# A DLRM tower on 8 cores: a factor of the pair products goes through PSUM, and loads, gathers and warm-up products move

## The chip, the cores and the metric

One Trainium2 chip, all 8 NeuronCores, the same program on each. A core has TensorE (PE, with its weight loads PEld), VectorE (DVE), ScalarE (ACT), GpSimd (POOL), SyncE (SP) and 16 DMA engines. A batch of 512 samples is split into 64 samples a core; there is no traffic between the cores. The metric is the device time of the slowest core, in microseconds (us), as the median of several runs.

## What is computed

39 embedding tables give 39 rows of 16 numbers for each sample. Three layers of a compressed interaction network follow, each a bilinear form of the embedding rows with the layer before, and then a small MLP:

```python
def _cin_layer(X0, Xi, W, b):
    H = W.shape[0]
    F0_, Fi = (X0.shape[1], Xi.shape[1])
    Wr = W.reshape(H, F0_, Fi)
    return jnp.einsum('hjk,bjd,bkd->bhd', Wr, X0, Xi) + b[None, :, None]
...
e = jnp.stack([tbl_0[ids[:, 0]], ..., tbl_38[ids[:, 38]]], axis=1)   # (512, 39, 16)
z = concat over the three layers of Xi.sum(axis=2)                   # (512, 384)
h = jnp.concatenate([z, dense_ctx], axis=1)
h = jnp.maximum(h @ W_top1 + b_top1, 0.0)
h = jnp.maximum(h @ W_top2 + b_top2, 0.0)
y = h @ W_top3
```

Everything is fp32.

## The kernel before

**Tiles.** The 64 samples of a core are 8 tiles of 8 samples; with 16 embedding columns that makes 128 (sample, column) rows, one for each partition.

**Layer 0** needs for each tile the products of all pairs of fields, 20 shifts by 39 fields, padded to 7 chunks of 117 pairs. For tiles 0 and 1 (the "singles") VectorE makes them with pairs along the free dimension (`pair_products`, L590), PE transposes them (`turn_pairs`, L713) and ScalarE copies them out (`copy_quad`, L480). For tiles 2 to 7 the gathered rows go to DRAM (`lay_rows`, L332), come back in pair order as two factors, `pair_first` (L351) and `pair_second` (L355, it lies in the old `w0_raw`), and one VectorE multiplication of 117 x 896 elements makes `quad` (`row_products`, L602, the instruction is L606). Seven matmuls by `w0_sum` (L737) then give x1 of the tile.

**Layer 1** is 10 chunks a tile of up to 4 fields: three matmuls (L755, L756, L759: high by high, low by high, high by low) leave a chunk in one of 5 PSUM banks. Some chunks are weighed by the embedding column and summed on VectorE (`sums`, L641), the others are weighed on ScalarE (`products`, L502) and summed on GpSimd (`sum_products`, L410 and L415; `finish_x2`, L427 and L434). Layer 2 is folded into small products (`form_g2`, L772, and `z3_terms`, L790), and the tail after tile 7 is the MLP.

**What sets the order.** Everything is in program order by hand, engine by engine: loops over tile t and chunk c, and tables that say at which (t, c) a step stands. The layer 0 products of tile t + 1 lie between the chunks of tile t: the 7 matmuls L737 in three parts from c = 4 on (c = 5 in tile 1), and `row_products` at the place that `PRODUCTS_AT` (L111) names. PE waits there for `quad`, and stops with all that stands behind.

**Queues.** POOL issues the 24 gathers (three a tile, L384) between its sums, one at a time, by `GATHER_STEPS` (L134): gathers 12 to 15 in its sums of tile 0, 16 to 18 in tile 1, 19 to 21 in tile 2, 22 and 23 in tile 3. Tile t needs gathers 3t to 3t + 2. SP's queue then runs, for each tile from 2 on, in this order: wait for its three gathers, three writes of the rows to DRAM (L336, L339), wait for them, one load for the stack (L364), one load of the first factor (L351) and three of the second (L355). ScalarE's queue loads W2 in five pieces of two chunks (L494) where `W2_AT` (L114) says.

**Unit products.** Before and between the first steps PE multiplies a unit matrix (`keep_warm`, L800): 18 before the first gather is in, 3 between the three parts of x0, 4 and 1 behind (`WARM`, L130, `WARM_BETWEEN`, L131). Each shows as two pieces in the trace.

**The low parts of W1** (`w1_low`, L574) are subtractions on VectorE, one a chunk; chunk c of tile 0 waits for its own on PE. `pair_products(1)` stands behind `w1_low(7)` at c = 3 of tile 0.

## Time and profile before

| what | value |
|---|---|
| median of 3 runs | 118.1 us (116.09 to 119.43) |
| the profiled execution's own time | 116.66 us |
| its slowest core (core 1), first to last instruction | 115.1 us |
| spans of the 8 cores | 110.0 to 115.1 us |
| PE busy | 100.3 us (87%) |
| DVE busy | 76.8 us (67%) |
| POOL busy | 73.8 us (64%) |
| ACT busy | 56.8 us (49%) |
| DMA moved | 11.16 MB, 97 GB/s on the mean |

The profile is of one execution. The page is of the slowest core, and the trace has all eight. "Idle before" is the time in which an engine had nothing running ahead of an instruction, with what ended it. `PEclk` is the clock that PE was granted as a share of 2.4 GHz; in the page's row it is in tenths, 9 being full. Rows called SPq, ACTq or POOLq are DMA issues, not the transfers.

### The profile page before, as it was taken

The page shows a single profiled execution, that of the slowest core. Times are in us where ns is not written, and L with a number is a line of the kernel's source. Part 1 is how long each engine was busy: PE and PEld are TensorE (multiplying, and loading weights), DVE is VectorE, ACT ScalarE, POOL GpSimd, SP SyncE. Part 2 cuts the span into 40 slices and gives each one's busy share as a digit, 9 for nine tenths or more (in the row PEclk, how much of TensorE's full clock was granted, in tenths as well). Part 3 has the DMA queues.
Part 4 walks back from the last instruction along what each step waited for, and adds up shares of the span by engine and source line. Part 5 has one row for each costly group of instructions (what it writes and reads, how often), then busy time and mean ns, then how long its engine had stood idle before and what let it go on. Part 6 is the DMA issues. An engine that isn't in the chain of part 4 may idle for free.

```text
span 115.1 us, 2755 instructions; the slowest of 8 cores (110.0 to 115.1 us)
## 1 busy us (share of the span) xinstructions
PE 100.3 (87%) x699; PEld 84.9 (74%) x699; DVE 76.8 (67%) x245; ACT 56.8 (49%) x192; POOL 73.8 (64%) x79
## 2 busy tenths in 40 slices
PE   0397997959994999999999299999999999999980
PEld 0397985838773886888886288888888887888860
DVE  0005377999799999699883883897891787861011
ACT  0413265987433158746397505764991457600120
POOL 1588108988998899899889880885885078540000
PEclk9999999999999999999999958999999999996798
DMA  1695879111623825827566034259400000000000
GB/s 20 125 259 127 195 202 309 35 19 14 164 24 83 254 36 99 245 42 191 174 154 185 12 94 96 60 125 329 184 6 0 3 0 6 0 0 6 0 0 0
DMA packets 13371, 11.16 MB, mean 97 GB/s; under 512 B 4502, under 2 KB 11176, under 8 KB 13357
## 3 DMA queue, kind: packets, MB, share of 16 engines
q1 hardware_dynamic: 11869, 8.27, 26.9%
q10 hardware_dynamic: 720, 2.56, 7.8%
q0 software_dynamic: 768, 0.16, 1.9%
q8 instruction: 6, 0.10, 0.4%
q14 instruction: 8, 0.07, 0.2%
HBM read 10.80 MB, written 0.18 MB: 95 GB/s over the span
## 4 chain that ended last, share of the span: by engine, by line
PE 53%; DMA 22%; issue 9%; DVE 7%; POOL 4%; SPq 2%; ACT 1%; DVEq 0%; POOLq 0%; ACTq 0%
DMA emb<-in_table_dram,row_of 12%; PE ps L755 9%; PE ps L759 9%; PE ps L756 9%; PE ps L737 8%; PE ps L790 5%; DMA w_raw<-x_rows 5%; DMA x_rows<-emb 4%; DVE acc L641 3%; PE ps L802 2%; POOL partial L410 2%; PE ps L720 2%; PE ps L772 2%; DMA index_raw<-in_index_dram 2%; DVE quad L606 1%
## 5 line engine op out<-in xcount | busy, mean ns | idle before, releaser
L641 DVE SCALAR_TENSOR_TENSOR acc<-ps,x,acc 128x128 f32<-128x128 f32 x177 | 48.7, 341 | 4.9 <-PE ps L759 4.2
L502 ACT ACTIVATE prod<-ps,x 128x128 f32<-128x128 f32 x119 | 33.9, 374 | 11.0 <-PE ps L759 10.8
L755 PE MATMUL ps<-w_hi,x_hi 128*128 128x512 f32 x80 | 35.2, 441 | 0.9 <-ACT x_hi L489 0.9
L384 POOL DMA_INDIRECT emb<-in_table_dram,row_of x24 | 26.1, 1088 | 11.4 <-ACT quad L483 5.4
L759 PE MATMUL ps<-w_hi,x_lo 128*128 128x512 f32 x80 | 31.4, 393 | 0.0
L756 PE MATMUL ps<-w_lo,x_hi 128*128 128x512 f32 x80 | 31.2, 390 | 0.0
L410 POOL TENSOR_TENSOR partial<-partial,prod 128x512 f32<-128x512 f32 (+1 forms) x14 | 18.4, 1313 | 11.0 <-ACT prod L502 10.2
L737 PEld LDWEIGHTS ps<-quad,w_sum 117*128 117x128 f32 x112 | 16.1, 201 | 7.3 <-issue 6.0
L737 PE MATMUL ps<-quad,w_sum 117*128 117x128 f32 x112 | 17.0, 287 | 4.1 <-DVE quad L606 4.1
L755 PEld LDWEIGHTS ps<-w_hi,x_hi 128*128 128x128 f32 x80 | 15.3, 192 | 4.0 <-issue 1.6
L759 PEld LDWEIGHTS ps<-w_hi,x_lo 128*128 128x128 f32 x80 | 15.2, 189 | 3.2
L756 PEld LDWEIGHTS ps<-w_lo,x_hi 128*128 128x128 f32 x80 | 15.2, 191 | 2.3
L802 PE MATMUL ps<-const_sb 128*128 128x128 f32 x58 | 9.5, 326 | 4.7 <-DMA const_sb<-in_consts_dram 4.7
L802 PEld LDWEIGHTS ps<-const_sb 128*128 128x128 f32 x58 | 8.8, 237 | 4.6 <-issue 4.6
L606 DVE TENSOR_TENSOR quad<-w_raw,pair_first 117x896 f32<-117x896 f32 x6 | 8.9, 1484 | 2.5 <-DMA w_raw<-x_rows 2.5
L410 POOL TENSOR_TENSOR partial<-prod 128x512 f32<-128x512 f32 x8 | 10.3, 1285 | 0.0
L489 ACT ACTIVATE x_hi<-ps,col_sb 128x128 fp32r<-128x128 f32 x8 | 2.9, 368 | 13.2 <-PE ps L737 13.2
L415 POOL TENSOR_TENSOR partial<-partial 128x256 f32<-128x256 f32 x8 | 8.2, 1031 | 0.9
L459 ACT ACTIVATE w_hi<-w_raw 128x512 fp32r<-128x512 f32 (+1 forms) x10 | 6.0, 627 | 4.2 <-DMA w_raw<-in_w_dram 4.2
L576 DVE TENSOR_TENSOR w_lo<-w_raw,w_hi 128x512 fp32r<-128x512 f32 (+1 forms) x10 | 7.0, 713 | 0.8 <-ACT w_hi L459 0.7
L477 ACT ACTIVATE spread<-x,const_sb 128x78 f32<-128x78 f32 x24 | 7.3, 371 | 0.1
L650 DVE TENSOR_TENSOR w_sum<-w_raw 117x896 f32<-117x896 f32 x1 | 1.1, 1092 | 8.7 <-DMA w_raw<-in_w_dram 8.7
(66 smaller groups left out, 82.8 us busy)
## 6 DMA issues: line engine op xcount, KB each, us to landing
w_raw<-x_rows SPq DMA_DIRECT2D x18, 136.5 KB
w_raw<-in_w_dram SPq DMA_DIRECT2D x9, 256.0 KB, 5.3
w_sb<-in_w_dram ACTq DMA_DIRECT2D x4, 512.0 KB, 5.1
w_raw<-in_w_dram SPq DMA_DIRECT2D x1, 819.0 KB
wt<-in_wt_dram SPq DMA_DIRECT2D x1, 768.0 KB, 5.9
wt<-in_wt_dram SPq DMA_DIRECT2D x1, 512.0 KB, 6.4
w_sb<-in_w_dram ACTq DMA_DIRECT2D x1, 448.0 KB, 6.2
emb<-in_table_dram,row_of POOLq DMA_INDIRECT x24, 3.2
```

The source lines that it names most:

```text
L384: nc.gpsimd.indirect_dma_start(emb[:, g, :], None, table, bass.IndirectOffsetOnAxis(row_of[:, g:g + 1], 0)).then_inc(s_field[t][n] if t < ...
L410: nc.gpsimd.tensor_tensor(into[:, 0:w], prod[:, t % 2, 0, 0:w] if k == 1 else into[:, 0:w], prod[:, t % 2, k, 0:w], ALU.add).then_inc(s_pa ...
L415: nc.gpsimd.tensor_tensor(into[:, 0:2 * H], into[:, 0:2 * H], into[:, 2 * H:4 * H], ALU.add).then_inc(s_partial, 1)
L477: nc.scalar.activation(spread[:, a:b, n, 0:F], x0[:, a:b, 0:F], ACT.Copy, scale=tile_mask[:, n:n + 1]).then_inc(s_spread_group, 1)
L502: nc.scalar.activation(prod[:, t % 2, k, x * H:(x + 1) * H], v(t * CHUNKS + c)[:, x * H:(x + 1) * H], ACT.Copy, scale=x0[:, t, j:j + 1]).t ...
L606: nc.vector.tensor_tensor(quad[:, t % 2, :].rearrange("q (c p) -> q c p", p=P), pair_second[:, t % 2, :].rearrange("q (c p) -> q c p", p=P ...
L641: nc.vector.scalar_tensor_tensor(out=into, in0=term, scalar=weight, in1=b1_row[:, :] if k == 0 else into, op0=ALU.mult, op1=ALU.add).then_ ...
L737: ins = nc.tensor.matmul(x1_ps[t], w0_sum[:, c * H:(c + 1) * H], quad[:, t % 2, c * P:(c + 1) * P], start=(c == 0), stop=(c == PAIR_CHUNKS ...
L755: nc.tensor.matmul(out, x1_hi[:, t, :], w1_hi[:, chunk_cols(c)], start=True, stop=False)
L756: nc.tensor.matmul(out, x1_hi[:, t, :], w1_lo[:, chunk_cols(c)], start=False, stop=False)
L759: nc.tensor.matmul(out, x1_lo[:, t, :], w1_hi[:, chunk_cols(c)], start=False, stop=True).then_inc(s_v, 1)
L802: nc.tensor.matmul(idle_ps, ident, ident, start=True, stop=True)
```

## The change

Five edits:

1. `pair_first` is no longer an SBUF tile with two slots but the first 128 columns of PSUM bank 5 (`quad_ps[1]`). The DMA L351 lands in a new SBUF tile `first_rows`, and ScalarE copies that to PSUM ahead of each `row_products` (`copy_first`). The multiplication then has one operand in SBUF and one in PSUM. Three waits for `s_quad_rows` on PE guard the bank.
2. `W2_AT`: the five W2 loads stand at (1, 3), (1, 6), (1, 9), (2, 2), (2, 5) and no more at (1, 6), (2, 3), (2, 9), (3, 3), (3, 9).
3. `GATHER_STEPS`: tile 0 issues five gathers (12 to 16), tile 1 has 17 to 19, tile 2 has 20 to 22, tile 3 has 23.
4. `pair_products(1)` stands ahead of `w1_low(7)`.
5. `WARM` goes from 18 to 16 and `WARM_BETWEEN` from 3 to 2.

```diff
-W2_AT = {(1, 6): 0, (2, 3): 2, (2, 9): 4, (3, 3): 6, (3, 9): 8}
+W2_AT = {(1, 3): 0, (1, 6): 2, (1, 9): 4, (2, 2): 6, (2, 5): 8}
...
-WARM = [18, 4, 1, 0]
-WARM_BETWEEN = 3
+WARM = [16, 4, 1, 0]
+WARM_BETWEEN = 2
...
-GATHER_STEPS = [GATHERS_HELD, 16, 19, 22, NGATHER]
+GATHER_STEPS = [GATHERS_HELD, 17, 20, 23, NGATHER]
...
-        pair_first = sb("pair_first", [PAIR_ROWS, 2, P])
+        first_rows = sb("first_rows", [PAIR_ROWS, 2, P])
...
+        pair_first = quad_ps[1][0:PAIR_ROWS, 0:P]
...
-                sp.dma_start(pair_first[:, t % 2, :], first).then_inc(s_pairs[t - SINGLES], 16)
+                sp.dma_start(first_rows[:, t % 2, :], first).then_inc(s_first_rows[t - SINGLES], 16)
...
+            def copy_first(t):
+                act.wait_ge(s_first_rows[t - SINGLES], 16)
+                if t > SINGLES:
+                    act.wait_ge(s_quad_rows, t - SINGLES)
+                nc.scalar.activation(pair_first, first_rows[:, t % 2, :], ACT.Copy).then_inc(s_first, 1)
...
+                    if (t, c) in PRODUCTS_AT:
+                        copy_first(PRODUCTS_AT[t, c])
...
-                dve.wait_ge(s_pairs[t - SINGLES], 16 * (CHUNK_DELTAS + 1))
+                dve.wait_ge(s_pairs[t - SINGLES], 16 * CHUNK_DELTAS)
+                dve.wait_ge(s_first, t - SINGLES + 1)
                 dve.wait_ge(s_x1_ps, t - 1)
...
-                    pair_first[:, t % 2, :].unsqueeze(1).broadcast_to([PAIR_ROWS, PAIR_CHUNKS, P]),
+                    pair_first.unsqueeze(1).broadcast_to([PAIR_ROWS, PAIR_CHUNKS, P]),
...
+                    if c == PAIR_PRODUCTS_AT and t + 1 < SINGLES:
+                        pair_products(t + 1)
                     if t == 0 and c + LO_FIRST < CHUNKS:
                         w1_low(c + LO_FIRST)
                     if c == SPREAD_EMB_AT and t + 1 < SINGLES:
                         spread_emb(t + 1)
-                    if c == PAIR_PRODUCTS_AT and t + 1 < SINGLES:
-                        pair_products(t + 1)
```

How the order of the instructions moves, at three places. VectorE in tile 0, chunks 2 to 4, before and then after (`w_lo` are the low parts of W1, `quad_t` the pair products of tile 1):

```order
L576 TENSOR_TENSOR w_lo<-w_raw,w_hi 128x512 x2
L641 SCALAR_TENSOR_TENSOR acc<-ps,x,acc 128x128 x4
L576 TENSOR_TENSOR w_lo<-w_raw,w_hi 128x512
L598 TENSOR_TENSOR quad_t<-ps,x 128x468
L598 TENSOR_TENSOR quad_t<-ps,x 128x312
L576 TENSOR_TENSOR w_lo<-w_raw,w_hi 128x512
```

```order
L588 TENSOR_TENSOR w_lo<-w_raw,w_hi 128x512 x2
L654 SCALAR_TENSOR_TENSOR acc<-ps,x,acc 128x128 x4
L610 TENSOR_TENSOR quad_t<-ps,x 128x468
L610 TENSOR_TENSOR quad_t<-ps,x 128x312
L588 TENSOR_TENSOR w_lo<-w_raw,w_hi 128x512 x2
```

The two pair products go ahead of one low part. GpSimd from the last sums of tile 0 on, before and after (the DMAs are gathers 15, 16 and 17, and after the change 15, 16, 17 and 18):

```order
L384 DMA emb<-in_table_dram,row_of 104x16
L410 TENSOR_TENSOR partial<-partial,prod 128x512 [waits s_partial,s_mul]
L410 TENSOR_TENSOR partial<-partial,prod 128x384 [waits s_partial,s_mul]
L415 TENSOR_TENSOR partial<-partial 128x256 [waits s_partial]
L427 TENSOR_TENSOR partial<-partial,acc 128x256 [waits s_partial,s_sum]
L434 TENSOR_TENSOR x<-partial 128x128 [waits s_partial]
L392 TENSOR_TENSOR spread<-const_sb,x 128x8x39 [waits s_x0,s_ready]
L410 TENSOR_TENSOR partial<-prod 128x512 [waits s_mul]
L384 DMA emb<-in_table_dram,row_of 104x16
L410 TENSOR_TENSOR partial<-partial,prod 128x512 [waits s_partial,s_mul]
L384 DMA emb<-in_table_dram,row_of 104x16
```

```order
L388 DMA emb<-in_table_dram,row_of 104x16
L414 TENSOR_TENSOR partial<-partial,prod 128x512 [waits s_partial,s_mul]
L388 DMA emb<-in_table_dram,row_of 104x16
L414 TENSOR_TENSOR partial<-partial,prod 128x384 [waits s_partial,s_mul]
L419 TENSOR_TENSOR partial<-partial 128x256 [waits s_partial]
L431 TENSOR_TENSOR partial<-partial,acc 128x256 [waits s_partial,s_sum]
L438 TENSOR_TENSOR x<-partial 128x128 [waits s_partial]
L396 TENSOR_TENSOR spread<-const_sb,x 128x8x39 [waits s_x0,s_ready]
L414 TENSOR_TENSOR partial<-prod 128x512 [waits s_mul]
L388 DMA emb<-in_table_dram,row_of 104x16
L414 TENSOR_TENSOR partial<-partial,prod 128x512 [waits s_partial,s_mul]
L388 DMA emb<-in_table_dram,row_of 104x16
```

One gather moves into tile 0, and gather 17, the last of tile 5, stands where gather 16 stood. ScalarE in tile 2, before and after (`w_sb` is W2; `ps<-first_rows` is the new copy):

```order
L477 ACTIVATE spread<-x,const_sb 128x2x39
L508 ACTIVATE g_flat<-ps 128x40x8
L477 ACTIVATE spread<-x,const_sb 128x2x39
L502 ACTIVATE prod<-ps,x 128x128 x4
L477 ACTIVATE spread<-x,const_sb 128x2x39
L494 DMA w_sb<-in_w_dram 128x1024
L477 ACTIVATE spread<-x,const_sb 128x2x39 x2
L502 ACTIVATE prod<-ps,x 128x128 x4
```

```order
L504 DMA w_sb<-in_w_dram 128x1024
L487 ACTIVATE spread<-x,const_sb 128x2x39
L479 ACTIVATE ps<-first_rows 117x128
L518 ACTIVATE g_flat<-ps 128x40x8
L487 ACTIVATE spread<-x,const_sb 128x2x39
L512 ACTIVATE prod<-ps,x 128x128 x4
L504 DMA w_sb<-in_w_dram 128x1024
L487 ACTIVATE spread<-x,const_sb 128x2x39 x3
L512 ACTIVATE prod<-ps,x 128x128 x4
L504 DMA w_sb<-in_w_dram 128x896
```

The last W2 load leaves ScalarE in the middle of tile 2 and no more at the end of tile 3, and the copy stands ahead of the products of chunk 2.

## Rows read from the trace of the kernel before

**Rows 1.** The eight cores: span and mean granted clock of each.

```profile
core 1: 115.1 us, clock 0.968
...
core 5: 111.8 us, clock 0.982
core 6: 114.5 us, clock 0.953
```

**Rows 2.** Waits of core 1: in total, times, longest.

```profile
PE ps L737 <- DVE quad L606: 4.1, 3, 2.3
```

**Rows 3.** Core 1 in time, tiles 4 and 5: start, duration, [idle before].

```profile
63.82 1.52 DVE L606 TENSOR_TENSOR quad<-w_raw,pair_first 117x896 f32<-117x896 f32 x1 [2.50 <-DMA w_raw<-x_rows]
...
65.48 0.91 PE L737 MATMUL ps<-quad,w_sum 117*128 117x128 f32 x6 [2.26 <-DVE quad L606]
```

**Rows 4.** Chain of core 1 from 60 us on: start, duration.

```profile
66.62 0.30 PE ps L756
...
69.06 0.43 PE ps L759
...
70.27 0.24 PE ps L755
```

**Rows 5.** Core 6 in time: VectorE in tile 1, PE in tile 4.

```profile
34.44 1.18 DVE L606 TENSOR_TENSOR quad<-w_raw,pair_first 117x896 f32<-117x896 f32 x1
...
64.91 0.91 PE L737 MATMUL ps<-quad,w_sum 117*128 117x128 f32 x6 [2.22 <-DVE quad L606]
```

**Rows 6.** Core 1 in time, all engines and queues, up to the pairs of tile 5.

```profile
35.45 1.61 POOL L410 TENSOR_TENSOR partial<-partial,prod 128x384 f32<-128x384 f32 x1 [0.20 <-POOL partial L410]
...
41.59 1.02 POOL L384 DMA_INDIRECT emb<-in_table_dram,row_of  x1 [0.18 <-POOL partial L410]
...
44.12 1.74 POOL L384 DMA_INDIRECT emb<-in_table_dram,row_of  x1 [0.18 <-POOL partial L410]
...
50.74 0.30 SPq L336 DMA_DIRECT2D x_rows<-emb  x1
...
52.39 1.49 DVE L606 TENSOR_TENSOR quad<-w_raw,pair_first 117x896 f32<-117x896 f32 x1
...
55.79 0.30 SPq L364 DMA_DIRECT2D x_stack<-x_rows  x1
...
56.96 1.51 SPq L355 DMA_DIRECT2D w_raw<-x_rows  x3
...
58.88 0.33 ACTq L494 DMA_DIRECT2D w_sb<-in_w_dram  x1
```

**Rows 7.** Core 1 in time, tile 1: VectorE and PE.

```profile
33.55 2.65 DVE L606 TENSOR_TENSOR quad<-w_raw,pair_first 117x896 f32<-117x896 f32 x1
...
36.35 0.91 PE L737 MATMUL ps<-quad,w_sum 117*128 117x128 f32 x6 [1.58 <-DVE quad L606]
```

**Rows 8.** VectorE of core 1 by shape: count, busy us, mean ns.

```profile
L598 DVE TENSOR_TENSOR quad_t<-ps,x 128x312 f32<-128x312 f32 x2 | 0.9, 472 | 0.0
...
L576 DVE TENSOR_TENSOR w_lo<-w_raw,w_hi 128x384 fp32r<-128x384 f32 x1 | 0.5, 543 | 0.0
```

**Rows 9.** Page: ScalarE products (busy, mean ns, idle before); gathers (us to landing).

```profile
L502 ACT ACTIVATE prod<-ps,x 128x128 f32<-128x128 f32 x119 | 33.9, 374 | 11.0 <-PE ps L759 10.8
...
emb<-in_table_dram,row_of POOLq DMA_INDIRECT x24, 3.2
```

**Rows 10.** Core 1 in time, start of the kernel and tile 0.

```profile
12.60 0.91 PE L802 MATMUL ps<-const_sb 128*128 128x128 f32 x6
...
24.33 0.68 DVE L576 TENSOR_TENSOR w_lo<-w_raw,w_hi 128x512 fp32r<-128x512 f32 x1
...
25.71 0.99 PE L720 MATMUL ps<-const_sb,quad_t 128*117 128x128 f32 x7 [1.31 <-DVE quad_t L598]
```

**Rows 11.** Core 1, stretches of 1 us: length, busy PE, PEld, DVE, ACT, POOL (with counts), PEclk, DMA share, GB/s.

```profile
42.00:43.00 1.00, 1.00 (x6) 0.75 (x5) 1.00 (x5) 0.09 (x1) 0.97 (x2) 1.00 0.06 16
...
67.00:68.00 1.00, 1.00 (x6) 0.91 (x5) 1.00 (x5) 0.00 (x0) 0.93 (x2) 0.50 0.16 39
```

More of the change, by code:

```diff
@@ L294, in bass_dlrm @@
         s_quad_rows = sem("s_quad_rows")
+        s_first_rows = [sem(f"s_first_rows{t}") for t in range(SINGLES, TILES)]
+        s_first = sem("s_first")
         s_stack = [sem(f"s_stack{group}") for group in range(GROUPS)]
@@ L710, in form_group @@
                 pe.wait_ge(s_stack[group], 16 * GROUP)
+                pe.wait_ge(s_quad_rows, group * GROUP + 1)
                 nc.tensor.transpose(x0_ps, x0_stack[:, group, :], ident[0:GROUP_ROWS, 0:GROUP_ROWS]).then_inc(s_x0_ps, 1)
@@ L826, in _ @@
                         pe.wait_ge(s_x0, x0_done(TILES - 1))
+                        pe.wait_ge(s_quad_rows, TILES - SINGLES)
                         z3_terms(0, range(F))
```

## Prediction

> **What bounds the kernel now.** I read the cores first, since the metric is the slowest one. They do not agree: core 1 needs 115.1 us, core 6 114.5 us, core 5 111.8 us [rows 1], and the fastest 110.0 us (the table of times). So 3 to 5 us of the metric belong to something that only some cores have. The list of waits names it on core 1: PE stood 4.1 us in 3 waits before a layer 0 matmul (L737) for VectorE's `quad`, the longest 2.3 us [rows 2]. In time, the long one is in tile 4: VectorE is idle for 2.50 us until the pair rows of tile 5 land, starts L606 at 63.82, and PE goes on at 65.48 after 2.26 us of nothing [rows 3]. Core 6 shows the same wait, 2.22 us [rows 5]; core 5 has none in tile 4. The wait has an after-effect: the granted clock reads 0.50 in 67 to 68 us, that is 1.2 GHz in place of 2.4 [rows 11], and a 512-column matmul of the chain takes 0.43 us where the next one at full clock takes 0.24 [rows 4]. Between 66.62 and 70.27 that costs 3.65 x (1 - 0.24/0.43) = 1.6 us.
>
> Upstream of the wait, gather 17 (the last of tile 5) is issued at 44.12, SP starts the row writes at 50.74, they are through at 55.79, the pair loads go out until 58.47, and VectorE has them at 63.82 [rows 6, 3]. That is a chain of POOL's issue order and DMA time, not of arithmetic.
>
> The other losses are in tiles 0 and 1. L606 of tile 2's pairs takes 2.65 us on core 1, and PE idles 1.58 us for it [rows 7]; on core 6 the same instruction takes 1.18 us [rows 5]. On core 1 it lies beside a GpSimd addition that itself takes 1.61 us [rows 6].
>
> **The change part by part.**
>
> *PSUM factor.* Six L606 with two SBUF operands become six with one in SBUF and one in PSUM. The trace has both kinds at other sizes: 312 columns with a PSUM operand take 472 ns, 384 columns with two SBUF operands 543 ns [rows 8]. The difference, 71 ns for 72 columns, is one column per ns, so the PSUM operand costs nothing that shows. From 472 ns, 896 columns give 0.47 + 584 x 0.001 = 1.06 us; core 6's 1.18 is the upper bound with two SBUF operands and little in its way. The page "SBUF — State Buffer" of the Trainium skill, section "Who interferes with whom", says that a VectorE instruction with two SBUF inputs competes with GpSimd's reads and one with a single SBUF input does not; by it L606 takes its 1.06 us every time, and were it not so here, up to 2.65 us and the 1.58 us wait would stay. The page "VectorE: DVE Perf Modes" (the section on the TRN2 errata) speaks against the edit: it gives a PSUM source 120 cycles of fixed cost and an SBUF source 58, which would be 0.06 us more for each L606. Rows 8 show no such step.
>
> In tile 1, L606 ends 1.6 us sooner, and PE's wait of 1.58 us goes; PE then runs into nothing, as its own pieces before it are done at 34.8. I take 1.6 for core 1. The bounds are 0 (core 6's instruction was short already) and 1.6. The copies on ScalarE are 6 of about 0.37 us [rows 9], 2.2 us on an engine that sat idle 11.0 us before its products alone. What hides them is this idle time; uncovered they would cost 0.4 each. The new wait stands ahead of ScalarE's products of that chunk: behind it are the products, a PSUM bank that PE wants back, POOL's sums, and POOL's gathers. It waits for the first factor, which is issued ahead of the three second ones that L606 awaits anyway. If the rows are late, ScalarE now stops too. From nothing to the length of the wait; I take nothing, since PE is stopped by L606 then anyway. PE's three new waits for `s_quad_rows` stand where the layer 0 matmuls have already waited for a value as high: nothing.
>
> *Gathers.* Gather 16 moves to tile 0, so gather 17 stands where 16 stood, at 41.59 and not 44.12. One more gather in tile 0 costs POOL 1.02 + 0.18 = 1.2 us; it gets back 0.5 at the start (below) and up to 0.6 from the addition of 1.61 us that no longer meets L606 [rows 6]. So gather 17 goes out at about 41.6: 2.5 us earlier. Before, it took 6.6 us to SP's start; the median of the 24 gathers is 3.2 to landing [rows 9]. With a W2 piece beside it I take 5, so that SP starts at 46.5 and not 50.74. Bounds: 44.8 to 48.2.
>
> *W2.* Three of the five loads (one at 58.88 [rows 6]) lay inside the chain from 50.74 to 63.82. Now all are issued before about 46 us. They fall into stretches where DMA has room: its share is 0.06 in 42 to 43 us [rows 11], between the landing of tile 4's rows and the loads that follow. The chain of 13.1 us from SP's start to L606 loses them; I take 0.5 us off, between 0 and 2. So the pair rows of tile 5 are there at 46.5 + 12.6 = 59.1 (56 to 61.3). The same pieces now meet the rows of tiles 4 and 5 between 38 and 50 us. A load of 512 KB on the 16 engines, beside 136 KB in small packets, can push these by 0 to 3 us; tile 4's L606 started at 52.39 with no wait [rows 6], and comes at about 49.8 now. I take nothing here, and this is the edit I trust least.
>
> VectorE will ask for tile 5's pairs at 63.82 - 2.50 - 2.6 = 58.7 (2.6 is what the edits before it save). So 0.3 to 0.4 us of wait is left of 2.3: 2.0 us saved. What is late next is PE itself. A wait this short has not lowered the clock: PE's 1.58 us in tile 1 left it full. So the 1.6 us go too.
>
> *Pair products earlier.* PE waits 1.31 us for `quad_t` of tile 1; the low part ahead of it takes 0.68 us [rows 10]. The first products come 0.6 us sooner, but PE's next chunk needs the low part that was pushed back, done only about 0.1 us before PE wants it. 0.5 us, bounds 0 and 0.7. Core 6 had no such wait.
>
> *Unit products.* Six pieces between two x0 parts take 0.91 us with their tail, 0.13 each in sequence [rows 10]; four are left, twice: 4 x 0.13 = 0.5 us off the chain to x0, as the embedding rows wait there already. The two from the 18 only lengthen an idle stretch of 0.7 us before the first gather is in. Bounds: 0.5 saved, or 2 lost if the clock drops (a rival below).
>
> **The sum**, against the profiled execution: core 1 is 115.1 - 0.5 - 0.5 - 1.6 - 2.0 - 1.6 = 108.9. Core 6: 114.5 - 0.5 - 1.9 - 1.6 = 110.5. Core 5: 111.8 - 0.5 - 0.5 = 110.8. The slowest is now core 5, 110.8, and with the 1.56 us around the span (116.66 - 115.1) 112.4. The median of the runs shown, 118.1, stands 1.4 above the profiled execution; this scatter comes partly from waits that go, so I carry 0.4 of it: **112.8 us**.
>
> **Rivals.**
>
> *A: the wait of tile 4 stays.* PE comes 2.6 us sooner, and the rows must come sooner by that before the first tenth of the wait is gone. If gather 17 still takes 6.6 us beside W2 and the row writes queue behind tile 4's pairs, they come 2.5 us sooner and nothing is gained at the end: core 1 keeps 115.1, and only the scatter differs. For it: both are DMA times, and 6.6 us was measured beside one W2 piece. Against it: three W2 pieces leave the chain. Time 117. Chance 0.14. The page "DMA: Bandwidth & Descriptors", section "Queues, rings and completion order", says that a DMA engine takes turns between queues a packet at a time, which is a reason for the small pair packets to wait behind W2's large ones. No row here separates the two.
>
> *B: the wait moves to tile 3.* W2's pieces between 38 and 46 us delay tile 4's pairs, and tile 5's behind them on SP's queue. VectorE asks 2.6 us earlier than at 52.4. It decides once they land over 2.6 us later than before: then each us is lost in tile 3 and again by tile 4's rows. At 4 us late, 1.4 + 2.3 us of waits and twice the 1.6 us of clock (in place of once) stand against 2.6 saved: 115.1 - 2.6 + 1.4 + 1.6 = 115.5 for the span; where ScalarE is held by its new wait as well and POOL's gathers with it, one such delay more (2.3 + 1.6 + 1.8 of late gather) gives 121.2, with 1.56 around it 122.8: slower than before. For it: gather 17 took 6.6 us in that stretch, so DMA was loaded there already. Against it: L606 of tile 4 stands with no wait [rows 6]. Chance 0.06 for the slow end.
>
> *C: the clock falls at the start.* PE idles 1.4 us before the first x0 part instead of 0.7 and has four products fewer after. One stretch at half clock costs what it cost in tile 4, 1.6 to 2 us: 112.8 + 2 = 114.8. Core 6, at mean clock 0.953 [rows 1], lost more clock than the one stretch explains. Against it: the products that go lay in waits, and what replaces them is the next step sooner, not idleness. Chance 0.08.
>
> *Forecast:* 0.72, within 109.5 to 115.5.
>
> **How the numbers follow.** Faster by over 2% (about what a measurement can tell from no change) means under 115.7. The forecast and C lie there almost whole: 0.79. Within 2%: A and the mild half of B: 0.15. Slower than 120.5: 0.06. The range, 109.5 to 117.3, has all terms at their better bounds below (core 5 with 0.7 less and a gather landing in 3.2 us on all cores, no disturbed core) and A's time above.
>
> **What would show it.** L606 near 1.08 us six times on every core; PE's wait before L737 in tile 1 gone; gather 17 issued near 41.6; the first SP write of tile 5 before 48 us; VectorE idle under 1 us before tile 5's L606 on cores 1 and 6, and no half clock near 67 us; the first L755 0.5 us sooner; `quad_t` wait near 0.7. Wrong would be: an L606 over 1.3 us (the mechanism), VectorE idle before the L606 of tile 3 or 4 (B), over 2 us before that of tile 5 (A), or a half clock in the first 30 us on most cores (C).

## The result, and the profile after

The changed kernel takes 112.09 us (median of 4 runs, 111.33 to 112.67), where the kernel before takes 117.6 us beside it: a ratio of 0.961, 95% interval 0.949 to 0.973. Predicted were 112.8 us and a range of 109.5 to 117.3. The profiled execution took 112.67 us, 2.0 us above its longest span. A program on eight cores has a faster and a slower state, and all ratios use only executions in the faster one, so they are not the quotients of the medians; the profiled executions of the kernel before and of experiments 4, 5 and 7 count as slower ones.

Five cores of the changed kernel (the others have 107.8 to 110.6 us):

```profile
core 1: 110.5 us, clock 0.996
core 2: 110.5 us, clock 0.985
...
core 4: 106.7 us, clock 0.994
core 5: 110.7 us, clock 0.994
core 6: 109.2 us, clock 0.997
```

Core 1 fell from 115.1 to 110.5 us, core 6 from 114.5 to 109.2, core 5 only from 111.8 to 110.7 [rows 1]. The lower ends of the two kernels stand 3.3 us apart (106.7 and 110.0), so the change also gained something on a core that had no long wait.

The functions moved by some lines: L606 is now L619, L737 is L751, L755, L756 and L759 are L769, L770 and L773, L502 is L512, L489 is L499, L494 is L504, L720 is L734, L384 is L388, L410 is L414, L598 is L610, L641 is L654, L711 (the stack's matmul) is L725, L790 is L804; SP's L336 and L339 are L340 and L343, its L351, L355 and L364 are L355, L359 and L368. ScalarE's new copy is L479. Core 1 in time, first VectorE's and PE's rows, then POOL's gather 17 (tile 1), SP's queue and ScalarE's W2 loads (start, duration, then what runs; in brackets the idle time before, and what ended it):

```profile
33.77 1.08 DVE L619 TENSOR_TENSOR quad<-w_raw,ps 117x896 f32<-117x896 f32 x1
...
45.14 1.09 DVE L619 TENSOR_TENSOR quad<-w_raw,ps 117x896 f32<-117x896 f32 x1 [1.95 <-DMA w_raw<-x_rows]
...
62.43 1.08 DVE L619 TENSOR_TENSOR quad<-w_raw,ps 117x896 f32<-117x896 f32 x1
...
24.86 0.99 PE L734 MATMUL ps<-const_sb,quad_t 128*117 128x128 f32 x7 [0.56 <-DVE quad_t L610]
...
35.00 0.91 PE L751 MATMUL ps<-quad,w_sum 117*128 117x128 f32 x6
...
46.37 0.91 PE L751 MATMUL ps<-quad,w_sum 117*128 117x128 f32 x6 [2.32 <-DVE quad L619]
...
41.73 1.02 POOL L388 DMA_INDIRECT emb<-in_table_dram,row_of  x1 [0.17 <-POOL partial L414]
...
35.39 1.66 SPq L359 DMA_DIRECT2D w_raw<-x_rows  x3
37.15 0.80 SPq L340 DMA_DIRECT2D x_rows<-emb  x1
38.00 3.54 SPq L343 DMA_DIRECT2D x_rows<-emb  x2
46.35 0.30 SPq L368 DMA_DIRECT2D x_stack<-x_rows  x1
...
49.13 0.41 SPq L340 DMA_DIRECT2D x_rows<-emb  x1
...
33.18 0.38 ACTq L504 DMA_DIRECT2D w_sb<-in_w_dram  x1
35.22 0.33 ACTq L504 DMA_DIRECT2D w_sb<-in_w_dram  x1
39.75 0.33 ACTq L504 DMA_DIRECT2D w_sb<-in_w_dram  x1
43.29 0.33 ACTq L504 DMA_DIRECT2D w_sb<-in_w_dram  x1
48.18 0.33 ACTq L504 DMA_DIRECT2D w_sb<-in_w_dram  x1
```

Three things are to be seen. The multiplication of the pairs takes 1.08 us in tile 1, where it took 2.65, and PE does not wait for it [rows 7]. The one for tile 5 starts at 62.43 with no wait, where it stood 2.50 us for its rows and started at 63.82 [rows 3]. And there is a new wait that the kernel before did not have: VectorE stands 1.95 us, and PE 2.32 us, for the pairs of tile 3, in tile 2. These pairs are loaded from 35.39 on, with W2 pieces issued at 33.18, 35.22, 39.75 and 43.29 around them. The issue of two row writes of tile 4 then takes 3.54 us, and SP passes their completion only at 46.35, 9.2 us after it began them.

The stretches of core 1 (per engine busy us and instructions, then the granted clock, the DMA share and GB/s):

```profile
core 1: us, PE busy (x) PEld busy (x) DVE busy (x) ACT busy (x) POOL busy (x), PEclk, DMA share, GB/s
...
41.00:44.00 3.00, 3.00 (x14) 2.10 (x12) 2.19 (x9) 1.11 (x6) 2.79 (x3) 1.00 0.88 214
...
67.00:68.00 1.00, 1.00 (x8) 0.87 (x7) 0.14 (x2) 0.51 (x2) 0.14 (x1) 1.00 0.00 0
```

In 41 to 44 us, where I had read room in the kernel before (0.06 in 42 to 43 us [rows 11]), the DMA engines are now busy for 0.88. The half clock at 67 us is gone, 1.00 in place of 0.50.

The wait in tile 2 is on five cores: VectorE stands 1.92 us on core 3, 2.17 on core 5, 2.41 on core 6, and PE 1.09 us on core 7. Cores 0, 2 and 4 have next to none, and core 4 is the one with 106.7 us. A good yardstick for its price is the distance from one L619 to the next, since nearly all the work of a tile lies between: 33.77 to 45.14 is 11.37 us here.

Not all of core 1's fall lies ahead of the tail. Its last pair product starts at 80.78 us, where it started at 83.66: 2.88 of the 4.6 us. The rest comes behind it. The products with W2 in the tail ran at half clock in the kernel before and run at full clock now (core 1, before and then after):

```profile
104.15 4.05 PE L790 MATMUL ps<-w_sb,g_flat 128*32 128x128 f32 x78
```

```profile
101.28 2.38 PE L804 MATMUL ps<-w_sb,g_flat 128*32 128x128 f32 x78
```

From the last pair product to the end core 1 takes 31.4 us before and 29.7 after. The long value stands on cores 1, 2, 6 and 7 before and on core 0 after; the other profiled executions have a half clock in the tail on none to three of their cores. No experiment ties it to the change.

Core 2 has no such wait and is as long all the same. Its rows at the border of tiles 0 and 1:

```profile
30.54 0.37 ACT L499 ACTIVATE x_hi<-ps,col_sb 128x128 fp32r<-128x128 f32 x1 [3.19 <-remote]
...
30.54 1.13 DVE L654 SCALAR_TENSOR_TENSOR acc<-ps,x,acc 128x128 f32<-128x128 f32 x4 [2.47 <-remote]
...
31.16 0.47 PE L769 MATMUL ps<-w_hi,x_hi 128*128 128x512 f32 x1 [2.25 <-issue]
```

```profile
33.00:35.00 2.00, 2.00 (x6) 1.55 (x5) 1.89 (x9) 0.00 (x0) 1.82 (x2) 0.50 0.01 2
```

ScalarE and VectorE stand still together, resume in the same instant, and PE stands 2.25 us behind them; the clock is at 0.50 in 33 to 35 us (the columns of the windows view as above). The profile names no local releaser. The cause isn't known.

### The profile page after: what moved, and what is told of

It is laid out like the page before. It is cut to its first block, busy times and chain, and to the rows that moved or that the text cites. A ratio compares the mean times of both kernels' runs of the same rounds, so it can differ in the third digit from the quotient of the medians.

```text
span 110.5 us, 2766 instructions; the slowest of 8 cores (106.7 to 110.7 us)
## 1 busy us (share of the span) xinstructions
PE 97.6 (88%) x691; PEld 82.5 (75%) x691; DVE 74.2 (67%) x245; ACT 57.7 (52%) x198; POOL 71.1 (64%) x79
## 3 DMA queue, kind: packets, MB, share of 16 engines
q10 hardware_dynamic: 720, 2.56, 7.8%
## 4 chain that ended last, share of the span: by engine, by line
PE 83%; issue 7%; DVE 3%; DMA 3%; ACT 1%; SPq 0%; DVEq 0%; ACTq 0%
PE ps L769 17%; PE ps L773 16%; PE ps L770 16%; PE ps L751 10%; PE ps L816 7%; PE ps L804 4%; PE ps L786 3%; DMA const_sb<-in_consts_dram 3%; PE ps L734 2%; PE ps L713 1%; DVE acc L654 1%; PE ps L794 1%; PE ps L850 1%; PE ps L909 1%; PE ps L899 1%
## 5 line engine op out<-in xcount | busy, mean ns | idle before, releaser
L654 DVE SCALAR_TENSOR_TENSOR acc<-ps,x,acc 128x128 f32<-128x128 f32 x177 | 49.1, 345 | 8.7 <-PE ps L773 5.1
L512 ACT ACTIVATE prod<-ps,x 128x128 f32<-128x128 f32 x119 | 33.8, 371 | 12.9 <-PE ps L773 11.9
L769 PE MATMUL ps<-w_hi,x_hi 128*128 128x512 f32 x80 | 35.5, 443 | 3.1 <-issue 2.3
L388 POOL DMA_INDIRECT emb<-in_table_dram,row_of x24 | 25.7, 1069 | 10.1 <-ACT quad L493 3.8
L773 PE MATMUL ps<-w_hi,x_lo 128*128 128x512 f32 x80 | 31.7, 396 | 0.2 <-issue 0.2
L770 PE MATMUL ps<-w_lo,x_hi 128*128 128x512 f32 x80 | 31.6, 395 | 0.0
L414 POOL TENSOR_TENSOR partial<-partial,prod 128x512 f32<-128x512 f32 (+1 forms) x14 | 17.7, 1267 | 10.9 <-ACT prod L512 10.1
L769 PEld LDWEIGHTS ps<-w_hi,x_hi 128*128 128x128 f32 x80 | 15.5, 194 | 6.5 <-issue 3.9
L773 PEld LDWEIGHTS ps<-w_hi,x_lo 128*128 128x128 f32 x80 | 15.4, 193 | 3.8 <-issue 0.6
L751 PEld LDWEIGHTS ps<-quad,w_sum 117*128 117x128 f32 x112 | 15.4, 191 | 2.7 <-issue 1.2
L770 PEld LDWEIGHTS ps<-w_lo,x_hi 128*128 128x128 f32 x80 | 15.4, 192 | 2.5
L751 PE MATMUL ps<-quad,w_sum 117*128 117x128 f32 x112 | 16.0, 275 | 0.5 <-DVE quad L619 0.5
L816 PE MATMUL ps<-const_sb 128*128 128x128 f32 x50 | 8.5, 334 | 4.7 <-DMA const_sb<-in_consts_dram 4.7
L816 PEld LDWEIGHTS ps<-const_sb 128*128 128x128 f32 x50 | 7.8, 243 | 4.7 <-issue 4.7
L414 POOL TENSOR_TENSOR partial<-prod 128x512 f32<-128x512 f32 x8 | 10.3, 1289 | 1.3 <-ACT prod L512 1.3
L499 ACT ACTIVATE x_hi<-ps,col_sb 128x128 fp32r<-128x128 f32 x8 | 2.9, 366 | 11.1 <-PE ps L751 7.1
L588 DVE TENSOR_TENSOR w_lo<-w_raw,w_hi 128x512 fp32r<-128x512 f32 (+1 forms) x10 | 6.5, 672 | 1.1 <-ACT w_hi L463 1.1
L619 DVE TENSOR_TENSOR quad<-w_raw,ps 117x896 f32<-117x896 f32 x6 | 6.5, 1080 | 0.2 <-issue 0.2
L419 POOL TENSOR_TENSOR partial<-partial 128x256 f32<-128x256 f32 x8 | 5.9, 736 | 0.9
```

Of the source, the lines that this page charges most:

```text
L388: nc.gpsimd.indirect_dma_start(emb[:, g, :], None, table, bass.IndirectOffsetOnAxis(row_of[:, g:g + 1], 0)).then_inc(s_field[t][n] if t < ...
L414: nc.gpsimd.tensor_tensor(into[:, 0:w], prod[:, t % 2, 0, 0:w] if k == 1 else into[:, 0:w], prod[:, t % 2, k, 0:w], ALU.add).then_inc(s_pa ...
L512: nc.scalar.activation(prod[:, t % 2, k, x * H:(x + 1) * H], v(t * CHUNKS + c)[:, x * H:(x + 1) * H], ACT.Copy, scale=x0[:, t, j:j + 1]).t ...
L588: nc.vector.tensor_tensor(w1_lo[:, chunk_cols(c)], w_raw[:, chunk_cols(c)], w1_hi[:, chunk_cols(c)].bitcast(F32), ALU.subtract).then_inc(s ...
L619: nc.vector.tensor_tensor(quad[:, t % 2, :].rearrange("q (c p) -> q c p", p=P), pair_second[:, t % 2, :].rearrange("q (c p) -> q c p", p=P ...
L654: nc.vector.scalar_tensor_tensor(out=into, in0=term, scalar=weight, in1=b1_row[:, :] if k == 0 else into, op0=ALU.mult, op1=ALU.add).then_ ...
```

## The experiments

The theory after the result: the PSUM factor and the front edits gain what was forecast; W2's early pieces cost the new wait; and earlier gathers together with them remove tile 5's wait. The rivals: the new wait has nothing to do with W2; the wait of tile 5 goes without W2's move, or without the gathers' as well; the pair product is short because of the time at which ScalarE copies, and not because of where its factor lies. Each ratio is to the kernel before on the same chip, with its 95% interval; kernels named as "same chip" can be compared directly. All variants compute the full output. Each was profiled once, so what is said of its waits rests on the eight cores of one execution.

**1. The changed kernel again**, as the yardstick of the first chip.

> The changed kernel once more, as the yardstick for the runs beside it: 112.1 us, 0.96 of the kernel before. On about half of the cores VectorE idles about 2 us before the pair product of tile 3 (in tile 2), on none before that of tile 5. Both theories expect this.

113.63 us, 0.984 (0.980 to 0.988). The gain is 1.6%, not 3.9%: the intervals don't overlap. VectorE stands over 1 us for the pairs of tile 3 on two cores only, 1.91 us on core 1 and 1.27 on core 0, where about half of the cores were expected; core 1 stands 1.00 us more for those of tile 4. The longest core, core 3 with 111.4 us, has neither. It was late from the start: PE stood 1.51 us ahead of the first part of x0, and the clock then fell to 0.50 in 14 to 17 us. From that part to the first L769 it needs 7.60 us, core 2 of the same execution 6.48 (10.88 to 17.36). Later PE stands for the stack load of tile 2, in a stretch in which the DMA share is 1.03 (39 to 41 us).

```profile
12.45 0.36 PE L713 MATMUL ps<-const_sb,emb_spread 104*128 104x13 f32 x2 [1.51 <-DVE emb_spread L597]
...
20.05 0.47 PE L769 MATMUL ps<-w_hi,x_hi 128*128 128x512 f32 x1 [0.71 <-ACT x_hi L499]
...
41.06 0.26 PE L725 MATMUL ps<-const_sb,x_stack 78*128 78x78 f32 x1 [1.78 <-DMA x_stack<-x_rows]
```

```profile
14.00:17.00 3.00, 3.00 (x16) 3.00 (x16) 1.99 (x5) 0.88 (x4) 0.00 (x0) 0.50 0.67 192
```

So the longest core of eight is set by waits that come and go between executions. Why the two comparisons differ by more than their intervals isn't explained; the first has only four runs of each kernel.

**2. W2 at its old places** (same chip as 1).

```diff
-W2_AT = {(1, 3): 0, (1, 6): 2, (1, 9): 4, (2, 2): 6, (2, 5): 8}
+W2_AT = {(1, 6): 0, (2, 3): 2, (2, 9): 4, (3, 3): 6, (3, 9): 8}
```

> The changed kernel with the five W2 loads back at (1, 6), (2, 3), (2, 9), (3, 3), (3, 9). Theory 1 (the new wait in tile 2 is a collision of the first two W2 pieces with tile 3's pair loads): the wait in tile 2 goes on all cores, but the pieces are again beside tile 5's rows, so a wait of 0 to 2 us before tile 5's pair product comes back; 111 to 113.5 us. Theory 2 (tile 3's pairs land when they always did and PE is merely earlier): the wait in tile 2 stays near 2 us, and tile 5's comes back too; 113 to 115 us.

111.69 us, 0.965 (0.957 to 0.972): 1.9 us faster than the changed kernel beside it, intervals apart. Core 1 in time, VectorE's rows first:

```profile
32.41 1.08 DVE L619 TENSOR_TENSOR quad<-w_raw,ps 117x896 f32<-117x896 f32 x1
41.57 1.09 DVE L619 TENSOR_TENSOR quad<-w_raw,ps 117x896 f32<-117x896 f32 x1 [0.19 <-issue]
...
58.87 1.07 DVE L619 TENSOR_TENSOR quad<-w_raw,ps 117x896 f32<-117x896 f32 x1
...
33.96 1.52 SPq L359 DMA_DIRECT2D w_raw<-x_rows  x3
35.58 0.40 SPq L340 DMA_DIRECT2D x_rows<-emb  x1
36.02 1.06 SPq L343 DMA_DIRECT2D x_rows<-emb  x2
41.52 0.30 SPq L368 DMA_DIRECT2D x_stack<-x_rows  x1
```

The distance is 9.16 us, not 11.37; the two row writes are issued in 1.06 us, not 3.54, and SP passes their completion 5.9 us after it began them, not 9.2. On SP's queue they stand behind tile 3's pair loads. VectorE's wait for tile 3's pairs is at most 0.37 us on every core, and that for tile 5's, which W2's move was supposed to help remove, did not come back: 0.27 us on core 0, none elsewhere. So the move of W2 costs about 2 us and buys nothing that shows. One piece of W2 lies beside tile 3's pair loads in the old order too (core 1 of the kernel before issues it at 34.97 us and starts the pair loads at 34.43); the early order puts a second one beside it. The rival in which the new wait has nothing to do with W2 falls as to its size; experiment 9 still has two waits of under 1 us.

**3. The gathers at their old places** (same chip as 1), W2 early.

```diff
-GATHER_STEPS = [GATHERS_HELD, 17, 20, 23, NGATHER]
+GATHER_STEPS = [GATHERS_HELD, 16, 19, 22, NGATHER]
```

> The changed kernel with gathers 16, 19 and 22 back in the next tile. If the earlier gather 17 is what brings tile 5's pairs in time, VectorE idles 1 to 3 us before tile 5's pair product on most cores, and with the half clock behind it the run is 1 to 3.5 us above the changed kernel. If moving W2 alone was enough, no wait there and a time within 0.5 us. The wait in tile 2 is the same in either case.

114.9 us (112.82 to 115.9), 0.985 (0.977 to 0.994). No core waits for tile 5's pairs, against what I expected; the waits that are there are those for tile 3's (2.27 us on core 1, 2.56 on core 3) and, on core 2, 1.51 for tile 4's. The median is 1.3 us above the yardstick, but not the ratio (0.985 against 0.984): no difference in time is shown, and the wait is not there. On cores 1 and 3, the longest of the profiled execution with 111.2 and 111.1 us, half clock follows the wait for tile 3's pairs. Core 3:

```profile
45.34 1.33 PE L751 MATMUL ps<-quad,w_sum 117*128 117x128 f32 x6 [3.10 <-DVE quad L619]
...
46.00:49.00 3.00, 3.00 (x12) 2.65 (x11) 1.26 (x5) 0.95 (x4) 1.93 (x3) 0.50 0.32 64
```

**4. The first factor in SBUF, as before** (same chip as 1): the copy, its semaphores and the PSUM place are taken out, and SP loads `pair_first` itself.

```diff
-        first_rows = sb("first_rows", [PAIR_ROWS, 2, P])
-        pair_first = quad_ps[1][0:PAIR_ROWS, 0:P]
+        pair_first = sb("pair_first", [PAIR_ROWS, 2, P])
...
-                    if (t, c) in PRODUCTS_AT:
-                        copy_first(PRODUCTS_AT[t, c])
```

> The changed kernel with the first factor in SBUF straight from the DMA, as before. My reading (contention of two SBUF operands with GpSimd): the pair product of tile 2 takes 1.1 to 2.8 us by core, others 1.1 to 2.0, and PE waits up to 1.7 us in tile 1; 0.5 to 1.5 us above the changed kernel. Rival (the 2.65 us was bad luck of that execution, or PE's lead is eaten by the wait in tile 2 anyway): within 0.4 us of the changed kernel, as what PE loses in tile 1 it would have waited in tile 2.

113.76 us, 0.984 (0.977 to 0.991): the same as the yardstick, though the product is long again. Core 4's first two:

```profile
33.64 2.28 DVE L606 TENSOR_TENSOR quad<-w_raw,pair_first 117x896 f32<-117x896 f32 x1
43.63 2.05 DVE L606 TENSOR_TENSOR quad<-w_raw,pair_first 117x896 f32<-117x896 f32 x1
```

PE waits 1.17 us for the first and 1.21 for the second. That this doesn't reach the time while W2 is early is a null result. A possible reading, not shown, is that a PE that comes later finds the rows closer; core 0 stood 3.88 us for tile 3's pairs here, with half clock behind it (0.50 in 48 to 50 us), so it isn't general.

**5. The kernel before with the new gathers alone** (second chip, as 6 to 8); the diff is that of 3, reversed.

> The kernel before with only the new gather steps (17, 20, 23). Theory 1 (the gathers alone bring tile 5's pairs in time, the W2 move is not needed): no idle VectorE before tile 5's pair product on any core, ratio 0.96 to 0.98 of the kernel before. Theory 2 (the rows need W2 out of the way too): a wait of 1 to 2.5 us there on two or more cores, ratio 0.985 to 1.0.

113.66 us, 0.986 (0.981 to 0.992), where 0.96 to 0.98 was expected if the gathers alone were enough. The wait for tile 5's pairs is left on one core:

```profile
63.61 1.91 DVE L606 TENSOR_TENSOR quad<-w_raw,pair_first 117x896 f32<-117x896 f32 x1 [1.07 <-DMA w_raw<-x_rows]
```

That is core 6; on core 1 the product starts at 62.53 with none. Gather 17 goes out at 41.9 to 43.0 us on the cores, SP's row writes of tile 5 begin at 45.6 to 47.9. The gathers alone do nearly all that I had credited to gathers and W2 together. On seven of the eight cores the products are still 1.5 to 2.8 us in tiles 1 to 3, and PE waits 1.20 us for one in tile 2.

**6. The kernel before with the PSUM factor alone.** The diff is that of 4, reversed.

> The kernel before with only the first factor through PSUM (ScalarE's copy and its waits included). Theory: each pair product takes 1.08 us on every core and PE's wait of 1.6 us in tile 1 goes, but PE then comes sooner to tile 5's pairs, whose time DMA sets: that wait grows by what is saved, so the slowest core gains 0 to 0.7 us, ratio 0.99 to 1.0. Rival: GpSimd, no more held up, issues its gathers earlier, and the wait does not grow: ratio 0.97 to 0.985.

113.85 us, 0.991 (0.987 to 0.996). I had expected the wait for tile 5's pairs to grow, since PE comes sooner and the rows don't. It shrank: 1.26 us on core 6, 0.69 on core 7, 0.17 on core 5, none on the others. On six cores the rows do come sooner: gather 17 goes out at 42.8 to 43.9 us, where the cores of the kernel before have 43.5 to 44.9 (its trace is that of another chip), gather 18 at 44.7 to 45.8 (46.2 to 47.7), and SP's row writes of tile 5 start at 47.0 to 49.4 (49.1 to 51.1). The other two, cores 1 and 3, are late altogether: gather 17 goes out at 45.9 and 45.4 us there, and PE comes late too. GpSimd's additions beside the product had been stretched too [rows 6], and its gathers queue behind them. So the PSUM factor reaches into the DMA chain. In the profiled execution cores 1 and 3 are the slowest (112.3 and 111.8 us, the others 107.8 to 109.3), and they have the standstill at the border, 2.37 and 2.39 us on PE. That this is why the gain of all runs is small is likely, and not shown.

**7. The changed kernel with the front edits undone** (18 and 3 unit products, `pair_products(1)` behind `w1_low(7)`).

```diff
-WARM = [16, 4, 1, 0]
-WARM_BETWEEN = 2
+WARM = [18, 4, 1, 0]
+WARM_BETWEEN = 3
```

> The changed kernel with 18 and 3 unit products and the pair products of tile 1 behind the low part again. PE's wait for tile 1's pair products is 1.3 us in place of 0.75 and the first layer 1 matmul is 0.5 us later. If PE's lead is eaten by the wait in tile 2 (rows of tile 3 set by DMA), the time is within 0.3 us of the changed kernel (ratio near 0.98); if it counts, 1.0 us above.

115.19 us, 0.994 (0.988 to 1.0005), where the changed kernel had 0.984 (0.980 to 0.988) on the first chip. The intervals just meet, on two chips: about 1 us for the front edits, as forecast, and no sharper than that; core 3 has the standstill here too (PE 2.55 us), and on core 5 PE stands 3.24 us for tile 3's pairs with half clock behind it (0.50 in 48 to 50 us). PE's wait for `quad_t` is 1.33 us on core 1, 0.56 with the edit.

**8. W2 late**, behind everything that the pairs of tiles 3 to 5 need.

```diff
-W2_AT = {(1, 3): 0, (1, 6): 2, (1, 9): 4, (2, 2): 6, (2, 5): 8}
+W2_AT = {(4, 3): 0, (4, 6): 2, (4, 9): 4, (5, 2): 6, (5, 5): 8}
```

> The changed kernel with the five W2 loads at (4, 3), (4, 6), (4, 9), (5, 2), (5, 5), in tiles 4 and 5 where SP's rows are ahead of need by 5 us. If the waits in tiles 2 and 3 are collisions with W2's first pieces, both go on all cores and the time is 1.5 to 2.5 us under the changed kernel, ratio 0.955 to 0.97. If tile 3's rows are simply slow, the wait in tile 2 stays near 2 us, and the ratio is 0.98. A new wait would stand before the first W2 matmul of tile 6 if the last piece came late.

112.47 us, 0.977 (0.971 to 0.982), short of the expected 0.955 to 0.97. No wait for pairs in tiles 2 and 3; instead a small one for those of tile 7, 1.04 us on core 4 and 0.58 on core 0. It moves with W2, which is a second sign that W2's pieces make it. And on core 2 PE now stands 1.73 us at 82.30 for W2 itself: this is too late.

**9. Number 2 again** on a third chip, as the yardstick for 10 to 12.

> The changed kernel with W2 loaded at the old places again, now as the yardstick for the two beside it on this chip: 1.5 to 2 us under what the changed kernel gave, ratio 0.96 to 0.97; no wait over 0.4 us before any pair product.

112.35 us, 0.962 (0.955 to 0.970); it was 0.965 in 2. Cores 1 and 5 have 0.92 and 0.95 us of wait for tile 3's pairs, where at most 0.4 was expected.

**10. W2 and gathers at their old places**: only the PSUM factor and the front edits are left (the diffs of 2 and 3 together).

> The changed kernel with both W2 and the gathers at their old places, so the factor in PSUM and the earlier start are left. Theory 1 (the gathers are what brings tile 5's rows in time): VectorE idles 1 to 3 us before tile 5's pair product on several cores, and the time is 1 to 3 us above the yardstick. Theory 2 (once GpSimd is not held up by VectorE, its gathers are early enough): waits under 1 us there, within 0.5 us of the yardstick.

111.69 us, 0.965 (0.958 to 0.973), the same as 9. All cores take 107.8 to 109.1 us, and none waits for tile 5's pairs. Core 1 (gather 17, SP's first row write of tile 5, the product):

```profile
43.38 0.99 POOL L388 DMA_INDIRECT emb<-in_table_dram,row_of  x1 [0.18 <-POOL partial L414]
...
47.58 0.30 SPq L340 DMA_DIRECT2D x_rows<-emb  x1
...
59.72 1.08 DVE L619 TENSOR_TENSOR quad<-w_raw,ps 117x896 f32<-117x896 f32 x1
```

The gather goes out 0.7 us sooner than in the kernel before, not 2.5, and the row writes begin 3.2 us sooner (50.74 [rows 6]): most of it is that they follow the gather's issue after 4.2 us here and after 6.6 there. That distance is 3.2 to 6.3 us over the cores here and 5.0 to 7.0 in the kernel before; why it is shorter isn't shown. The pairs are there at 59.72. Neither table edit is needed for what I had built the forecast on.

This kernel differs from that of experiment 6 by the front edits alone, and the ratios are 0.965 and 0.991, their intervals far apart, though on two chips. By this comparison the front edits are worth about 2.6%, by experiment 7 about 1%. The standstill at the border may be a part of the difference: it is on two cores of experiment 6 and on none here.

**11. W2 in the middle**, between tile 3 and tile 5.

```diff
-W2_AT = {(1, 3): 0, (1, 6): 2, (1, 9): 4, (2, 2): 6, (2, 5): 8}
+W2_AT = {(3, 6): 0, (4, 2): 2, (4, 5): 4, (4, 8): 6, (5, 2): 8}
```

> The changed kernel with W2 loaded at (3, 6), (4, 2), (4, 5), (4, 8), (5, 2), behind tile 5's rows and ahead of tile 7's. If W2's place matters only by what it collides with, no wait before any pair product is over 0.4 us and the time is within 0.5 us of the yardstick, at best 0.5 us under it, since the old places left waits of 0.2 to 0.3 us only.

112.22 us, 0.971 (0.965 to 0.978), no better than 9. VectorE waits at most 0.19 us for the pairs of tiles 3 to 7; its largest wait is 0.88 us for those of tile 2 on core 0, ahead of W2's first piece.

**12. ScalarE copies the factor, but to SBUF.** This takes the timing of the copy and the place of the factor apart.

```diff
-        pair_first = quad_ps[1][0:PAIR_ROWS, 0:P]
+        pair_first = sb("pair_first", [PAIR_ROWS, P])
```

> The changed kernel, but ScalarE copies the first factor to another SBUF tile and not to PSUM; copy, waits and order stay. If it is the second SBUF operand that lets GpSimd stretch the pair product, it takes 1.1 to 2.8 us again, over 1.4 in tiles 2 to 4 on most cores. If what helped is that ScalarE's copy sets another moment for it, it stays at 1.08 us.

There are only two runs, 116.25 and 120.56 us, so its time is rough. The rows are plain (core 0):

```profile
32.07 1.08 DVE L619 TENSOR_TENSOR quad<-w_raw,pair_first 117x896 f32<-117x896 f32 x1
41.46 2.87 DVE L619 TENSOR_TENSOR quad<-w_raw,pair_first 117x896 f32<-117x896 f32 x1 [0.19 <-issue]
...
43.55 1.65 POOL L388 DMA_INDIRECT emb<-in_table_dram,row_of  x1 [0.18 <-POOL partial L414]
```

Same instructions at the same places, 2.87 us in place of 1.08, and the gather issue beside it takes 1.65 in place of 0.99. On each core at least one product of tiles 2 to 4 takes over 1.4 us, where the changed kernel has none over 1.09. It is the second SBUF operand that lets the product be stretched, not the moment of the copy.

## Why the prediction came out right, and where it did not

**The time was right, and not by all of its steps.** The forecast said that core 5 would be slowest with 110.8 us, and it is, with 110.7. Its parts are other ones: the forecast had left the unexplained loss of core 5 in place; measured, core 5 stands 2.17 us for tile 3's pairs. That the two agree is luck. Core 1 is the better test. Forecast were 108.9 us, 6.2 less than before; measured are 110.5, 4.6 less. Of these, 1.7 us come from the tail, where a half clock of the kernel before is absent; the sum has no such term, so this is luck too. Ahead of the tail the gain is 2.9 us and not 6.2. The distance between L619 in tiles 1 and 2 is 2.2 us longer (11.37 against 9.16) by the wait that the forecast did not have. And the first edits gave less on this core than their terms: the layer 0 matmuls in tile 1 start 1.35 us sooner (35.00 us, 36.35 before [rows 7]), where the sum has 0.5 + 0.5 + 1.6. Of this shortfall of 1.25 us, 0.8 is there already at the border of tiles 0 and 1 (before, and then after):

```profile
30.42 0.48 PE L755 MATMUL ps<-w_hi,x_hi 128*128 128x512 f32 x1 [0.19 <-ACT x_hi L489]
```

```profile
30.20 0.47 PE L769 MATMUL ps<-w_hi,x_hi 128*128 128x512 f32 x1 [0.53 <-ACT prod L512]
```

The transposes of tile 1's pair products start 0.85 us sooner (24.86 us, 25.71 before [rows 10]), this matmul only 0.22.

**PSUM factor: right in its mechanism.** L619 takes 1.07 to 1.09 us on every core and in every tile (1.06 was worked out), and the tile 1 wait of 1.58 us is gone. Experiment 12 shows the reason. The page "SBUF — State Buffer" of the Trainium skill, section "Who interferes with whom", had it so, and the trace agrees: two SBUF inputs up to 2.87 us, one input 1.08. The 0.06 us more for a PSUM source, from "VectorE: DVE Perf Modes" (TRN2 errata), doesn't show: an undisturbed product with two SBUF operands also takes 1.08 us (experiment 4). The copies take 0.26 to 0.34 us each, less than the 0.37 taken. ScalarE's new wait, which the forecast took as nothing, is 1.16 us on core 1 in tile 1. Taken too small was what GpSimd gains: the forecast booked 0.6 us for its stretched addition, and not that gather 17's own issue had been stretched as well (1.74 us [rows 6], 1.02 now). What the edit is worth in time is less clear than its rows: 0.9% alone (experiment 6), nothing while W2 is early (experiment 4).

**Wait before tile 5's pairs and the half clock: right in outcome, wrong in cause.** Both are gone on all eight cores. The half clock was not a sure consequence of the wait even before: on core 7 PE stood 2.21 us at the same place and kept its full clock. The forecast gave 2.5 us to the gathers and 0.5 to W2. Experiments 5, 6 and 10 show three ways to most of it: the gathers alone (one wait of 1.07 us left), the PSUM factor alone (one of 1.26), or the latter with the front edits, with no wait at all. What was mis-sized is how little was needed. Gather 17 went out at 41.73 us (41.6 was forecast), but the last W2 piece at 48.18 and not before 46, and SP's row writes began at 49.13 on core 1, 49.09 on core 5 and 47.32 on core 6, not at 46.5, outside the bounds of 44.8 to 48.2 on two of these. The gain of the early gather is eaten in SP's queue, by the row writes of tile 4 that are through only at 46.35. In the kernel before SP was ready and waited for the gather; now the gather waits for SP.

**W2: wrong, the step that failed.** The text says of the collision with the row transfers "I take nothing here, and this is the edit I trust least", with 0 to 3 us as bounds. It costs about 2 us (experiment 2). The mechanism is that of rival B, one tile earlier than its text has it: not tile 4's pairs in tile 3, but tile 3's in tile 2, with 1.02 us more in tile 3 on core 3. My error was in the reading: I took the DMA share of one stretch (0.06 in 42 to 43 us) for the whole. The same view of the kernel before has 0.84 in 38 to 41 us, and the first two pieces go out at 33.18 and 35.22, beside the three pair loads at 35.39. The size was off as well: the text sets 136 KB of rows against W2's 512, but each tile has three such loads and the first factor, 468 KB in all (the DMA list of the changed kernel, core 1):

```profile
w_raw<-x_rows SPq DMA_DIRECT2D x18, 136.5 KB
...
first_rows<-x_rows SPq DMA_DIRECT2D x6, 58.5 KB
```

B's price was too high for the changed kernel: one wait of 2 us, with no half clock behind it in either of its two profiled executions, and no second delay through POOL that shows. But in other executions with W2 early the clock does fall to 0.50 behind the wait: after 2.62 and 3.10 us of PE's wait in experiment 3, 4.48 in experiment 4 and 3.24 in experiment 7. The page "DMA: Bandwidth & Descriptors", section "Queues, rings and completion order", speaks of engines that take turns between queues a packet at a time. The row writes' 9.2 us beside W2's large packets and 5.9 without them agree with it in sign; no run separates turns from plain lack of bandwidth.

**Front edits: near the forecast in their own rows, unsettled in time.** `quad_t` 0.56 us where "near 0.7" was said; the first L769 starts at 18.06 us on core 1, the first L755 at 18.42: 0.36 sooner, 0.5 forecast. Rival C, the clock at the start, did not come in the profiled execution of the result: core 1 is at full clock there, and where core 2 lost it, the standstill at the border came first. It did come on core 3 in experiment 1, the same kernel, where it costs about 1.1 us, an estimate from 7.60 against 6.48 us. Of the ten profiled executions with fewer unit products three have a half clock between 12 and 17 us, on one core each; none of the four with 18 and 3 has it. That is too few to say that the edit makes it.

**Rival A** is out: no core keeps the wait. Its time did not follow from its own numbers either: with the rows 2.5 us sooner L606 starts 2.5 us sooner, so core 1 would have ended near 112.6 us and not at 115.1.

**The best version.** The change without its W2 edit (experiments 2 and 9) beats both kernels: 111.69 us against 113.63 for the changed kernel on the same chip, and 0.962 to 0.965 of the kernel before. With the gathers put back too, it is as fast (experiment 10).

**Left open:** the standstill of ScalarE at the border of tiles 0 and 1, on five of seven cores together with VectorE (not on core 5 of the kernel before), which costs PE 2.2 to 2.6 us on one or two cores of six of the profiled executions and makes some of the slowest cores. All four executions with the old front have it, and of the ten with the new front two, with a weaker case (1.82 us on PE) in experiment 8; whether the front edits make it rarer isn't settled. Open too are what decides the half clock in the tail, worth 1.7 us on the cores that have it; why the gain was 3.9% in one comparison and 1.6% in another; and what the front edits are worth, 1% or 2.6%.

## What to carry to other kernels

Before a load is moved into a stretch, read the DMA share of every stretch from its issue to its landing, and list the small transfers on other queues there: the price is paid by whoever waits for those. When a change joins an edit that frees an engine with edits that move work, time them apart; here the first, with the front edits, already removed the wait that the table edits were made for, and one of these lost 1.9 us. Compare the stretch from a late landmark to the end as well, before the whole fall of a core is credited to a change: here 1.7 of 4.6 us lay there. And a VectorE instruction stretched by an SBUF neighbour also stretches the neighbour: what that one issues afterwards comes sooner too.

## What the runs showed of the hardware

- **The length of an idle stretch alone does not set the clock.** PE stood 2.32 us on core 1 and 2.75 us on core 5 of the changed kernel in tile 2, and the granted clock stayed at 1.00 in each microsecond up to 51. It stood 2.21 us on core 7 of the kernel before, and the clock stayed at 1.00 there, while on core 6, after 2.22 us at the same place [rows 5], its mean is 0.57 in the same stretch (below, core 7 and then core 6). It stood 2.25 us on core 2 at the border of tiles 0 and 1, and 2.26 in the kernel before [rows 3], and was at 0.50, that is 1.2 GHz, soon after each (33 to 35 us, and 67 to 68 [rows 11]).

```profile
66.00:70.00 4.00, 4.00 (x25) 3.47 (x24) 3.29 (x14) 1.27 (x6) 2.44 (x3) 1.00 0.39 103
```

```profile
66.00:70.00 4.00, 4.00 (x17) 3.49 (x16) 1.96 (x8) 0.30 (x2) 1.98 (x3) 0.57 0.52 128
```

- **A DMA issue can itself be long.** SP's two row writes on core 1 took 3.54 us to issue with two of W2's pieces ahead of them, and 1.06 with W2 at its old places (experiment 2); over the cores 0.85 to 3.54 and 0.85 to 2.16.
- **ScalarE's fp32 copy from SBUF to PSUM** of 117 x 128 takes 0.26 to 0.34 us.
